# Dot products of a recommendation tower sent through DRAM and back as packed pairs, with row ids spread by TensorE

### What does this kernel compute?

```python
e = jnp.stack([tbl_0[ids[:, 0]], ..., tbl_31[ids[:, 31]]], axis=1)     # 512 x 32 x 128
dot = jnp.einsum('bnd,bmd->bnm', e, e)
z = dot[:, iu, ju]                                                    # iu < ju: 496 pairs
h = jnp.concatenate([z, dense_ctx], axis=1)                           # 512 x 512
h = jnp.maximum(h @ W_top1 + b_top1, 0.0)                             # 512 x 512
h = jnp.maximum(h @ W_top2 + b_top2, 0.0)                             # 512 x 256
y = h @ W_top3                                                        # 512 x 1
```

### What was edited?

- The ids of the twelve picked features come in as one 12 x 512 array; TensorE spreads each row to 128 partitions by a product with a column of ones in that feature's row, and ScalarE copies it to fp16. The twelve broadcast loads are gone.
- Eight row banks instead of six; each of the eleven picks after the first is followed by a transposed bank (nine before).
- The dot products of a group are copied by one instruction on ScalarE and one on VectorE (eight smaller ones on each before), stored to DRAM by four DMAs for a block of 128 samples, and read back by four DMAs with a skewed stride (33 instead of 32), so that each of 31 rows yields 16 pairs. Together with the dense features that makes 512 rows, all used.
- Layer 1 sums over these 512 rows: blocks 0 and 1 as one part of 256 samples, then block 2, then block 3. All layers are placed behind `dot_group(6)`.

```diff
+            def spread_ids(t):
+                pe.matmul(id_ps[t % IDS_HELD][:, :], select[:, t:t + 1].broadcast_to([PICK, P]), pick_id[:, :],
+                          start=True, stop=True).then_inc(spread, 1)
...
-                sp.dma_start(pick_id_sb[:, t % IDS_HELD, :],
-                             pick_ids[t:t + 1, :].broadcast_to([P, B])).then_inc(pick_ids_in[t], 16)
...
+            sp.dma_start(id_sb[:, :, :], row_ids).then_inc(row_ids_in, 16)
+            sp.dma_start(pick_id_i[:, :], pick_ids).then_inc(pick_ids_in, 16)
+            for t in range(PICK):
+                table_load(t)
...
+            for r in range(BLOCKS):
+                sp.wait_ge(dots_act, 2 * r + 2)
+                sp.wait_ge(dots_dve, 2 * r + 2)
+                for s in range(4):
+                    sp.dma_start(dot_out[r][s, 0:F * F, :].rearrange("(a j) g -> a j g", j=F),
+                                 dot_sb[32 * s:32 * s + 32, r % 2, F * (s % 2):F * (s % 2) + F, :]
+                                 ).then_inc(dots_stored[r], 16)
+                sp.wait_ge(dots_stored[r], 64)
+                skewed = dot_out[r].rearrange("s (a x) g -> a s x g", x=F + 1)
+                for q in range(4):
+                    sp.dma_start(pairs[32 * q:32 * q + 32, r, :, :, :].rearrange("a s c g -> a s (c g)"),
+                                 skewed[:, :, 1 + PC * q:1 + PC * (q + 1), :].rearrange("a s c g -> a s (c g)")
+                                 ).then_inc(pairs_in[r], 16)
...
-TABLES_HELD, IDS_HELD, HOT, ROWS_HELD = 3, 4, 12, 6
-JQ, JC = 4, 8
+TABLES_HELD, IDS_HELD, HOT, ROWS_HELD = 3, 4, 12, 8
+PAIR_K = 16
+PC = F * PAIR_K // P
+PARTS = [(0, 2), (2, 3), (3, 4)]
...
+            def sum1(part, n):
+                r0, r1 = PARTS[part]
+                for c in range(PC):
+                    last = pe.matmul(h1_ps[part][n], w1_sb[:, c, n * P:(n + 1) * P], pairs[:, r0:r1, :, c, :],
+                                     start=(c == 0), stop=(c == PC - 1))
+                return last
...
+            for k in range(TURNED + 3, NB - 2):
+                turn(k)
             dot_group(4)
             dot_group(5)
             dot_group(6)
+            pe.wait_ge(weights_in, 64)
+            pe.wait_ge(pairs_in[0], 64)
+            pe.wait_ge(pairs_in[1], 64)
+            sum1(0, 0)
+            sum1(0, 1).then_inc(h1_done, 1)
+            sum1(0, 2)
+            sum1(0, 3).then_inc(h1_done, 1)
+            turn(NB - 2)
             dot(7, 0)
+            turn(NB - 1)
             dot(7, 1)
+            pe.wait_ge(h1_dve, 1)
+            pe.wait_ge(h1_act, 1)
+            pe.wait_ge(pairs_in[2], 64)
+            for n in range(N1):
+                last = sum1(1, n)
+            last.then_inc(h1_done, 1)
+            for n in range(N2):
+                for c in range(N1):
+                    last = sum2(0, n, c)
+            last.then_inc(h2_done, 1)
+            pe.wait_ge(pairs_in[3], 64)
...
+            for n in range(N1):
+                sum1(2, n).then_inc(h1_done, 1)
```

More of the change, by code:

```diff
@@ L19 @@
 STEPS = sorted(set(KR))
-BLK, GRP, SUB = 128, 64, 32
-BLOCKS = B // BLK
-BANKS = 5
+GRP, BLK = 64, 128
+GROUPS, BLOCKS = B // GRP, B // BLK
+TB, SUB = 4, 32
+MORE = GF - 4 * TB
+BANKS = 1 + BLK // SUB
 NB = BLOCKS * BANKS
-TB = 4
-TABLES_HELD, IDS_HELD, HOT, ROWS_HELD = 3, 4, 12, 6
-JQ, JC = 4, 8
+TILES = [TB if k % BANKS else MORE for k in range(NB)]
+TILE0 = [sum(TILES[:k]) for k in range(NB + 1)]
+TURNED = PICK - 1
+TABLES_HELD, IDS_HELD, HOT, ROWS_HELD = 3, 4, 12, 8
 CTX = 16
+PAIR_K = 16
+PC = F * PAIR_K // P
 H1, H2 = 512, 256
 N1, N2 = H1 // P, H2 // P
+PARTS = [(0, 2), (2, 3), (3, 4)]
 def build(nc, row_ids, pick_ids, tables, picked, context, w1, w2, small, y):
-    f32, bf16, i32 = mybir.dt.float32, mybir.dt.bfloat16, mybir.dt.int32
-    f16 = mybir.dt.float16
+    f32, f32r, i32 = mybir.dt.float32, mybir.dt.float32r, mybir.dt.int32
+    bf16, f16 = mybir.dt.bfloat16, mybir.dt.float16
     ALU = mybir.AluOpType
@@ L59, in build @@
         own_row = sb("own_row", [P, len(STEPS), KRMAX], f32)
-        pick_id_sb = sb("pick_id_sb", [P, IDS_HELD, B], i32)
-        pick_id = sb("pick_id", [P, IDS_HELD, B], f16)
-        table = sb("table", [P, TABLES_HELD, KRMAX * D], f32)
+        pick_id_i = sb("pick_id_i", [PICK, B], i32)
+        pick_id = sb("pick_id", [PICK, B], f32r)
+        spread_id = sb("spread_id", [P, IDS_HELD, B], f16)
+        select = sb("select", [PICK, PICK], f32r)
+        home = sb("home", [P, 2, 2 * F, BLK // 4], f32)
+        table = home[:, :, :, :].rearrange("p i c g -> p (i c g)")[:, 0:TABLES_HELD * KRMAX * D].rearrange(
+            "p (t n) -> p t n", t=TABLES_HELD)
         rest = sb("rest", [P, TABLES_HELD, KRMAX * D], f32)
@@ L65, in build @@
         onehot = sb("onehot", [P, HOT, B], bf16)
-        table_hi = table[:, :, :].bitcast(bf16).rearrange("p t (n two) -> p t n two", two=2)[:, :, :, 1]
+        table_hi = table.bitcast(bf16).rearrange("p t (n two) -> p t n two", two=2)[:, :, :, 1]
         rest_hi = rest[:, :, :].bitcast(bf16).rearrange("p t (n two) -> p t n two", two=2)[:, :, :, 1]
         parts = [table_hi, rest_hi, low[:, :, :]]
-        feat = sb("feat", [P, JC, B], f32)
-        w1_sb = sb("w1_sb", [P, JC, H1], f32)
+        dot_sb = home
+        pairs = sb("pairs", [P, BLOCKS, 4, PC, BLK // 4], f32)
+        w1_sb = sb("w1_sb", [P, PC, H1], f32)
         w2_sb = sb("w2_sb", [P, N1, H2], f32)
         small_sb = sb("small_sb", [P, N1 + 2 * N2], f32)
-        h1 = sb("h1", [P, 2, N1, BLK], f32)
-        h2 = sb("h2", [P, 2, N2, BLK], f32)
+        h1 = sb("h1", [P, N1, B], f32)
+        h2 = sb("h2", [P, N2, B], f32)
         y_row = sb("y_row", [1, B], f32)
@@ L80, in build @@
         w3 = small_sb[:, N1 + N2:N1 + 2 * N2]
[L82 to L93, removed]
+        turn_ps = [pb(f"turn_ps{i}") for i in range(2)]
+        dot_ps = [[pb(f"dot_ps{i}{j}") for j in range(2)] for i in range(2)]
+        pick_ps = [pb(f"pick_ps{i}") for i in range(2)]
+        id_ps = [dot_ps[i % 2][i // 2] for i in range(IDS_HELD)]
+        h1_ps = [[pick_ps[n // 2][:, 2 * BLK * (n % 2):2 * BLK * (n % 2 + 1)] for n in range(N1)],
+                 [pick_ps[0][:, BLK * n:BLK * (n + 1)] for n in range(N1)],
+                 [bank[:, 0:BLK] for bank in (turn_ps[0], turn_ps[1], dot_ps[0][0], dot_ps[0][1])]]
+        h2_ps = [[pick_ps[1][:, 2 * BLK * n:2 * BLK * (n + 1)] for n in range(N2)],
+                 [pick_ps[0][:, BLK * n:BLK * (n + 1)] for n in range(N2)],
+                 [bank[:, 0:BLK] for bank in (dot_ps[1][0], dot_ps[1][1])]]
+        y_ps = [pick_ps[1][0:1, 0:2 * BLK], pick_ps[1][0:1, 2 * BLK:3 * BLK], pick_ps[0][0:1, 2 * BLK:3 * BLK]]
+        dot_out = [nc.dram_tensor(f"dot_out{r}", (4, F * (F + 1), BLK // 4), f32).ap() for r in range(BLOCKS)]
         row_ids_in = sem("row_ids_in")
-        pick_ids_in = [sem(f"pick_ids_in{t}") for t in range(PICK)]
+        pick_ids_in = sem("pick_ids_in")
         table_in = [sem(f"table_in{t}") for t in range(PICK)]
@@ L114, in build @@
         dots = sem("dots")
-        feat_act = sem("feat_act")
-        feat_dve = sem("feat_dve")
+        dots_act = sem("dots_act")
+        dots_dve = sem("dots_dve")
+        dots_stored = [sem(f"dots_stored{r}") for r in range(BLOCKS)]
+        pairs_in = [sem(f"pairs_in{r}") for r in range(BLOCKS)]
         h1_done = sem("h1_done")
@@ L127, in width, with samples, copy_dots @@
             return KR[t] * D
[L129 to L140, removed]
+        def samples(part):
+            r0, r1 = PARTS[part]
+            return slice(BLK * r0, BLK * r1)
+        def copy_dots(copy, grp, j):
+            at = GRP // 4 * (grp % 2) + GRP // 8 * j
+            return copy(dot_sb[:, grp // 2 % 2, :, at:at + GRP // 8],
+                        dot_ps[grp % 2][j][:, :].rearrange("p (g c) -> p c g", c=2 * F))
         block = ctx.enter_context(nc.Block())
@@ L145, in _, with table_load @@
         def _(sp):
[L146 to L149, removed]
-                sp.dma_start(pick_id_sb[:, t % IDS_HELD, :],
-                             pick_ids[t:t + 1, :].broadcast_to([P, B])).then_inc(pick_ids_in[t], 16)
+            def table_load(t):
                 if t >= TABLES_HELD:
@@ L176, in _ @@
                     pool.wait_ge(turned, k - ROWS_HELD + 1)
-                for i in range(TB):
-                    c = k * TB + i
+                for i in range(TILES[k]):
+                    c = TILE0[k] + i
                     pool.indirect_dma_start(
@@ L202, in make_onehots @@
                         dve.wait_ge(picked_done, c - HOT + 1)
-                    i = STEPS.index(KR[t])
-                    dve.tensor_scalar(onehot[:, c % HOT, :], pick_id[:, t % IDS_HELD, :],
-                                      own_row[:, i, k:k + 1], None, ALU.is_equal).then_inc(onehot_ready, 1)
+                    dve.tensor_scalar(onehot[:, c % HOT, :], spread_id[:, t % IDS_HELD, :], own_row[:, i, k:k + 1],
```

(211 more changed lines are left out.)

111 lines of the change are left out of this document (43 added, 68 removed).

### What did one profiled run look like?

How to read it: one execution, slowest core, us unless ns; L and a number is a source line. 1 busy time by engine, 2 the same in 40 slices (tenths; PEclk the granted TensorE clock), 3 DMA queues, 4 the chain that set the end, 5 groups by cost and what they waited for, 6 DMA issues and landing times.

```text
span 160.4 us, 2998 instructions
## 1 busy us (share of the span) xinstructions
PE 135.5 (84%) x1216; PEld 94.7 (59%) x1222; DVE 86.9 (54%) x218; ACT 51.4 (32%) x124; POOL 80.5 (50%) x88
## 2 busy tenths in 40 slices
PE   0049999999999999999979999799868977647994
PEld 0013454555454455545378998699658966527992
DVE  0299999998898889277029505402741043352010
ACT  3130322440442144123049932001652025462001
POOL 4777777777778777777734773772600000000000
PEclk9999999999999999999999999999999999685699
DMA  3992367646754774989310210220100000000000
GB/s 75 338 356 53 79 235 246 212 115 215 247 145 153 243 223 104 248 315 367 108 48 22 53 49 18 64 54 16 49 20 0 4 0 0 4 0 0 0 0 1
DMA packets 7023, 17.97 MB, mean 112 GB/s; under 512 B 1873, under 2 KB 2513, under 8 KB 6866
## 3 DMA queue, kind: packets, MB, share of 16 engines
q1 hardware_dynamic: 4450, 12.54, 23.5%
q0 software_dynamic: 2560, 5.25, 12.8%
HBM read 17.78 MB, written 0.00 MB: 111 GB/s over the span
## 4 chain that ended last, share of the span: by engine, by line
PE 78%; DVE 9%; ACT 7%; DMA 3%; issue 2%; SPq 1%; DVEq 0%
PE pick_ps L360 41%; PE pick_ps L394 16%; PE dot_ps L382 10%; ACT feat L267 5%; DVE feat L138 4%; DMA table<-picked 3%; PE turn_ps L369 3%; DVE h L208 3%; PE dot_ps L394 2%; PE turn_ps L394 2%; ACT emb L267 1%; PE pick_ps L406 1%; PE pick_ps L433 1%; DVE rest L191 1%; DVE low L194 1%
## 5 line engine op out<-in xcount | busy, mean ns | idle before, releaser
L179 POOL DMA_INDIRECT rows<-tables,row_no x80 | 79.6, 996 | 34.3 <-issue 23.2
L360 PE MATMUL pick_ps<-onehot,table 128*128 128x512 bf16 x97 | 37.7, 389 | 10.2 <-DVE onehot L204 10.1
L360 PE MATMUL pick_ps<-onehot,rest 128*128 128x512 bf16 x96 | 37.4, 390 | 0.1
L360 PE MATMUL pick_ps<-onehot,low 128*128 128x512 bf16 x95 | 36.9, 388 | 0.1
L204 DVE TENSOR_SCALAR onehot<-pick_id,own_row 128x512 bf16<-128x512 f16 x98 | 31.5, 382 | 2.3 <-PE pick_ps L360 2.0
L138 DVE COPY feat<-dot_ps 16x128 f32<-16x128 f32 (+3 forms) x72 | 19.9, 276 | 19.9 <-PE dot_ps L382 19.0
L394 PE MATMUL pick_ps<-feat,w_sb 128*128 128x128 f32 x208 | 26.0, 288 | 4.0 <-ACT feat L267 4.0
L267 ACT ACTIVATE emb<-pick_ps 128x512 f32<-128x512 f32 x12 | 12.9, 1076 | 49.1 <-PE pick_ps L360 49.1
L394 PEld LDWEIGHTS pick_ps<-feat,w_sb 128*128 128x128 f32 x208 | 25.1, 202 | 4.6 <-ACT feat L267 4.3
L360 PEld LDWEIGHTS pick_ps<-onehot,table 128*128 128x128 bf16 x98 | 9.8, 100 | 21.1 <-issue 10.6
L267 ACT ACTIVATE feat<-dot_ps 16x128 f32<-16x128 f32 (+3 forms) x72 | 18.3, 254 | 10.9 <-PE dot_ps L382 10.2
(11 more groups left out here) (32 smaller groups left out, 41.0 us busy)
## 6 DMA issues: line engine op xcount, KB each, us to landing
table<-picked SPq DMA_DIRECT2D x11, 512.0 KB, 3.6
pick_id_sb<-pick_ids SPq DMA_DIRECT2D x12, 256.0 KB, 4.1
w_sb<-w SPq DMA_DIRECT2D x1, 2048.0 KB
rows<-tables,row_no POOLq DMA_INDIRECT x80, 2.8
table<-picked SPq DMA_DIRECT2D x1, 640.0 KB, 7.4
w_sb<-w SPq DMA_DIRECT2D x1, 512.0 KB
feat<-context SPq DMA_DIRECT2D x1, 256.0 KB, 8.5
id_sb<-row_ids SPq DMA_DIRECT2D x1, 80.0 KB, 1.9
```

Of the source, the lines that this page charges most:

```text
L179: pool.indirect_dma_start(rows[:, k % ROWS_HELD, i, :], None, tables, bass.IndirectOffsetOnAxis(ap=row_no[:, c:c + 1], axis=0)).then_inc(r ...
L360: last = pe.matmul(out, part[:, at, D * k:D * (k + 1)], onehot[:, c % HOT, :], start=(k == 0 and m == 0), stop=(k == KR[t] - 1 and m == le ...
```

### What were the times without the change?

| what | value |
|---|---|
| time, median of 3 runs | 162.18 us (161.59 to 163.24) |
| profiled execution, its own time | 162.2 us |
| its span in the trace | 160.4 us |
| TensorE busy | 135.5 us, 84% of the span |
| VectorE, ScalarE, GpSimd busy | 86.9, 51.4, 80.5 us |
| chain that ended last: TensorE's share | 78% |
| of it the picks, layers 1 and 2, the dot products | 41%, 20%, 10% (lines 360; 394; 382) |
| granted TensorE clock, mean | 0.968 of full speed |

### Did it help?

Faster: a run takes 12.8% less time than it did.

| | before | after |
|---|---|---|
| time, median of 4 runs | 161.88 us (161.02 to 163.24) | 141.33 us (140.72 to 141.89) |
| profiled execution, its span | 162.2 us, 160.4 us | 141.89 us, 140.1 us |
| first pick starts | 10.08 us | 8.69 us |
| first dot product starts | 81.14 us | 85.20 us |
| layer 1 on TensorE, all blocks | 32.3 us | 14.6 us |

After to before is 0.8723 (95% interval 0.8645 to 0.8801): 20.6 us less. The first half became longer: the first dot product comes 4.1 us later. From there to the end it is 54.9 us instead of 79.3. All of the gain lies in the second half.

What follows compares the result with a forecast made beforehand. TensorE was taken to bound the kernel from the first pick to the end. The terms summed as 162.2 - 14.7 - 1.5 - 1.5 - 10 + 2 + 4 + 3 = 143.5 us, 8 times in 10 between 138 and 151.

Steps and rivals of the forecast that it cites:

- Layer 1: On TensorE, summing 512 rows instead of 1,024 saves 14.7 us over four blocks, about 1.5 more at the last block's lower clock.
- The copies: Between dot groups, about 2.4 us each on the chain, they shrink to one instruction an engine, saving an estimated 10 us.
- The clock after the change: At the end, in block 3's last layers, the clock falls while TensorE waits, adding 3 us.
- Start and spreads: Before and among the picks: first table 1.5 us earlier without broadcasts; eight spreads, at least 0.22 us each, add about 2.
- The way through DRAM: Stores and reads, about 9 us a block, hidden for blocks 0 to 2; last pairs and late gathers add 4 us waiting.
- The other side: Small packets and blocking waits make each block's DRAM trip 18 us; four in a row, halved clock, 164 us; slower: chance 0.03.

### Why was the forecast right?

Measured were 141.33 us where 143.5 had been forecast, with a range of 138 to 151. The main cause of the 20.6 us is the halved sum of layer 1; the second is that each engine copies a group's dot products with one instruction in place of eight. In the kernel before, the halved sum alone brought 12.8 us (160.15 to 147.4), the single copies alone 9.1 (to 151.05), both together 22.8 (to 137.34). In the kernel after, doing layer 1's products twice gave back 12.1 us (141.33 to 153.4). All the rest of the change, the way through DRAM that makes the short sum possible among it, costs 2.6 us net, sure to about 1.5.

That the forecast came within 2.2 us is in part luck. It gave the two main causes 26.2 us (14.7, 1.5 and 10), where both together brought 22.8, and it charged the rest 7.5 us (2, 4 and 3 added, 1.5 saved), where the rest costs 2.6: errors of 3.4 and 4.9 us that largely cancel.

- **Layer 1, forecast 14.7 us and 1.5 more at the lower clock: the first was right, the second came by another way.** In the trace layer 1 fell from 32.3 to 14.6 us, 17.7 less. It stood on the chain in full: with the sum halved alone, TensorE's waits did not change by a tenth of a us. But then it fell by 14.3 us, 3.6 in each block; the last block stayed at the lower clock (a mean of 0.55) and saved no more than the others. Of the further 3.4 us most is that block's clock: in the kernel before, the single copies alone took 2.9 us from its layer 1.
- **The copies, forecast 10 us: the size was nearly right, in part by luck.** Measured were 9.1 us. Between the two traces, idle time fell by only 6.4 us; 4.3 us more are the clock, which the forecast did not connect with the copies. Before, TensorE had worked 4.17 of the 8.50 us from 137 to 145.5 us, waiting on transposes and copies, and layer 1 of the last block then began at a granted clock of 0.50, which is the level of 1.2 GHz, and took 10.2 us. With the single copies TensorE had worked 6.09 of the 8.53 us ahead of that layer, which then had 1.00, the level of 2.4 GHz, and took 7.3. The Trainium skill, page "TensorE: Matmul & The Clock Gate", section "Part 1: The HAM clock gate", says that a clock gate lets through a share of the pulses, set by how busy TensorE has recently been, and that this share has two values only; these two stretches agree.
- **The clock after the change, forecast 3 us lost at the end: the term that was mis-sized.** From 119.4 us to the end the granted clock was 1.00, although TensorE waited 2.0 us for the last pairs. It fell elsewhere: after a wait of 2.3 us for gathers, three dot groups took 7.2 us at a mean of 0.78, about 1 us more than three times the 2.08 us of a group ahead of it. Without this term the forecast would have been 140.5 us.
- **Start and spreads, forecast 1.5 us saved and 2 us added: the step that failed, without harm to the sum.** The first pick did start 1.4 us earlier, and the eight spreads cost 3.4 us (0.42 each, twice the 0.22 of a bf16 pass of the same width). But neither is seen at the end. With the ids by broadcast loads again, and no spreads, the first dot product started 3.9 us earlier, TensorE then waited 4.7 us for gathers instead of 2.3, and the kernel took 141.39 us, no less than the 141.33 of the kernel after. The forecast had TensorE bound the kernel from the first pick to the end, and had said that the gathers hold the last transposes only little; in fact the 80 gathers, one every 1.25 us, set when the second half of the dot products starts: at 98.4 to 100.8 us in four kernels whose picks ended up to 4 us apart. TensorE's gain or loss ahead of that mostly changes how long it waits there.
- **The way through DRAM, forecast 9 us for a block, hidden but for the last one, and 4 us of waiting with the gathers': right.** The last block took 8.4 us, from its first store's issue at 120.25 us to its pairs at 128.6, of which TensorE waited 2.0; 2.3 us were the gathers'. With the last block's layer 1 fed from pairs that were already there, the kernel took 139.01 us, 2.4 us less than the 141.39 just named, which ran on the same chip. The Trainium skill, page "DMA: Bandwidth & Descriptors", section "Anatomy of one DMA", gives a transfer that GpSimd issues a fixed cost of about 2 us whatever its size; the reads of 64 KB here, which SyncE issues, landed after a median of 2.1 us, near that figure, but by another path than the page's.
- **The other side, 164 us by a way through DRAM of 18 us a block in a row:** it did not come. Blocks 0 to 2 were stored and read back under the dot products and gathers.

What stays open is where each of the 2.6 us lies that the rest costs. The two waits, 4.3 us, are more than enough for it, but only the wait for pairs was taken away by itself. The rest may also hold savings: with eight row banks instead of six, GpSimd waited 0.6 us for a free bank instead of 9.6. The banks and the new order of the layers were not run alone.

### What carries over to other kernels?

A sum that carried zeros through a product on the critical chain was paid for in full here; packing it by a way through DRAM paid, because other work covered all but the last block's way. Few large copies in place of many small ones saved their own idle time and also kept TensorE's clock up: price both. Before you count a saving in the first half of a kernel, look for another stream (here the gathers) that reaches the same point at the same time, for what TensorE gains ahead of that point it then spends waiting.

### What did the runs show that was not expected?

- A spread, a product of 12 rows with 512 columns in float32r, held TensorE for 0.42 us; a bf16 product of 128 rows with as many columns held it for 0.22.
- A gather of 128 rows usually took GpSimd 0.94 us, but in each profile of the kernel after and its variants a few took 1.1 to 2.0 us (besides the first, four to six of the 72 ahead of the fifth group of dot products), so that the 72nd was issued anywhere from 94.2 to 96.6 us. Since the gathers stand on the chain there, much of the spread between executions may come from them; this was not tested.
- Wider products saved nothing in layer 1: a product of 256 columns took twice as long as one of 128 (16 in 7.12 us for two blocks, 32 in 7.36 for one block before). The saving is the halved sum alone.
